# Splitting the probabilities on GpSimd, one copy of both mixing halves, and a new order of every engine's work

**Profile.** One profiled execution on the slowest core, in us unless ns is written; L12 is line 12 of the kernel. 1 busy time (PEld: TensorE's weight loads), 2 busy tenths in 40 slices (PEclk: granted clock), 3 DMA queues, 4 the chain that ended last, 5 costly groups with the idle time before them and its releaser, 6 DMA issues.

```text
span 470.2 us, 23415 instructions; the slowest of 8 cores (461.9 to 470.2 us)
## 1 busy us (share of the span) xinstructions
PE 423.5 (90%) x8870; PEld 322.5 (69%) x8870; DVE 394.8 (84%) x1418; ACT 376.5 (80%) x1476; POOL 287.7 (61%) x438
## 2 busy tenths in 40 slices
PE   7988999999999979889898988898988989898986
PEld 3775567687777757767676766777776767676654
DVE  5775898988899957899998999998999998999823
ACT  3573577979798947989989898989899998989755
POOL 1355887764677744487775768775878755665200
PEclk9787888888888857999999999999999999999999
DMA  7700222231121210222231212401222310000100
GB/s 184 227 3 1 57 60 68 59 115 40 52 66 58 79 68 20 59 59 59 59 123 42 59 58 61 135 29 43 60 59 75 116 31 26 26 27 24 28 2 19
DMA packets 22863, 28.61 MB, mean 61 GB/s; under 512 B 4192, under 2 KB 20960, under 8 KB 22752
## 3 DMA queue, kind: packets, MB, share of 16 engines
q1 hardware_dynamic: 22464, 26.77, 19.3%
q10 hardware_dynamic: 288, 0.33, 0.2%
HBM read 18.24 MB, written 0.20 MB: 39 GB/s over the span
## 4 chain that ended last, share of the span: by engine, by line
PE 60%; ACT 22%; issue 10%; DVE 7%; POOL 0%; ACTq 0%; DVEq 0%
PE PS L648 10%; PE PS L668 9%; PE PS L417 8%; ACT L912 8%; PE PS L554 6%; PE PS L567 6%; PE PS L597 4%; ACT heads L885 4%; PE PS L699 2%; PE PS L582 2%; PE PS L620 2%; ACT pe L860 2%; ACT sq L835 2%; ACT gate L908 2%; PE PS L584 1%
## 5 line engine op out<-in xcount | busy, mean ns | idle before, releaser
L1239 POOL TENSOR_TENSOR rsum<-rt 128x256 f32<-128x256 f32 (+1 forms) x144 | 100.4, 717 | 65.2 <-DVE rt L1075 42.7
L1227 POOL TENSOR_TENSOR sq_lo<-sq 128x256 bf16<-128x256 f32 (+1 forms) x144 | 91.0, 640 | 56.9 <-ACT sq L835 56.2
L860 ACT ACTIVATE pe<-sh,rn 128x64 f32<-128x64 f32 x288 | 96.7, 336 | 1.8
L885 ACT ACTIVATE heads<-PS 64x128 f32<-64x128 f32 (+1 forms) x288 | 75.3, 262 | 19.3 <-PE PS L648 15.3
L554 PE MATMUL PS<-xs,w_qkv 128*128 128x128 bf16 (+1 forms) x864 | 70.2, 222 | 0.0
L835 ACT ACTIVATE sq<-PS 128x256 f32<-128x256 f32 (+1 forms) x144 | 52.9, 368 | 21.0 <-PE PS L554 18.8
L417 PE MATMUL PS<-filler 128*128 128x512 bf16 x164 | 60.8, 424 | 7.4 <-ACT heads L885 5.9
L648 PEld LDWEIGHTS PS<-pT,v_before 32*128 32x128 bf16 x1584 | 43.9, 94 | 33.7 <-issue 24.6
L648 PE MATMUL PS<-pT,v_before 32*128 32x64 bf16 x1584 | 65.4, 192 | 0.7 <-ACT heads L885 0.6
L648 PE MATMUL PS<-pT,v_own 32*128 32x64 bf16 x1584 | 64.0, 191 | 0.0
L1064 DVE STREAM_SHUFFLE partner<-PS 128x256 f32<-128x256 f32 (+1 forms) x144 | 60.8, 422 | 0.0
(11 more groups left out here) (125 smaller groups left out, 940.6 us busy)
## 6 DMA issues: line engine op xcount, KB each, us to landing
w_qkv<-in_w_qkv SPq DMA_DIRECT2D x48, 192.0 KB, 2.9
v_before<-v_own SPq DMA_DIRECT2D x72, 96.0 KB, 2.0
wo<-in_wo SPq DMA_DIRECT2D x6, 512.0 KB, 4.7
w<-in_w SPq DMA_DIRECT2D x6, 384.0 KB, 4.8
v_before<-v_own SPq DMA_DIRECT2D x48, 32.0 KB, 1.9
w<-in_w SPq DMA_DIRECT2D x6, 192.0 KB, 5.7
rot<-in_rot SPq DMA_DIRECT2D x1, 768.0 KB, 6.4
wq_a_sb<-in_wq_a ACTq DMA_DIRECT2D x1, 256.0 KB, 3.6
```

Of the source, the lines that this page charges most:

```text
L860: last = act.activation(pe_[:, n % R3, cols], sh[:, n % R3, cols], ACT.Exp, scale=rn[:, n % R4, 2 * j + h:2 * j + h + 1], accum_out=total[ ...
L885: last = act.activation(dst[:, g:], src[:, g:], ACT.Copy)
L1227: pool.tensor_tensor(pairs_of(sq_lo[:, n % R3, c, :])[:, :, u:], pairs_of(words)[:, :, u:], pairs_of(part(words, HIGH))[:, :, u:], ALU.sub ...
L1239: pool.tensor_tensor(pairs_of(rsum[:, n % R4, c, :])[:, :, u:], turned_by(0), turned_by(1), ALU.add).then_inc(rotsum[c], 1)
```

**Starting point.**

- median of 3 runs: 472.73 us (471.47 to 474.62)
- profiled execution: 472.13 us, span of its slowest core 470.2 us
- spans of the eight cores: 461.9 to 470.2 us
- TensorE matmul (PE) busy: 423.5 us, 90%
- VectorE (DVE) busy: 394.8 us, 84%
- ScalarE (ACT) busy: 376.5 us, 80%
- GpSimd (POOL) busy: 287.7 us, 61%
- chain that ended last: PE 60%, ACT 22%, issue 10%, DVE 7%

**Task.**

```python
x = layernorm(x + sparse_attention(x))            # first block ("_a" in the kernel)
def ffn(x):                                       # second block, 6 layers
    for i in range(6):
        q, k, v = split(shift_tokens(x) @ Wqkv[i])          # 16 heads of 64
        q, k = rotary(l2norm(q) * qs[i]), rotary_inv(l2norm(k) * ks[i])
        sim = where(mask, -big, 8 * q @ k_window.T)         # windows of 32, own and the one before
        x = (softmax(sim) @ v_window) @ Wo[i] + x
        h = layernorm(shift_tokens(x)) * g[i] + b[i]
        a, gate = split(h @ W1[i] + b1[i])
        x = (a * gelu(gate)) @ W2[i] + b2[i] + x
    return x
out = layernorm(x + ffn(x))
```

**Modification.** GpSimd makes the low part of the probabilities, which VectorE made. The two halves of the mixing write disjoint columns of the same two PSUM banks, so that the second half no longer waits for a copy, and `keep_heads` copies both at once into `heads`, which now has the layout chunk, pair, column. The table load for Gelu, the gates and the load back are one call, and each engine's loop has a new order with other lags between stages. Twenty fillers instead of fourteen run at the start. The diff leaves out the renamed semaphores' other waits (`mixed[1]` becomes `mixed`).

```diff
...
 P = 128
 CORES = 8
-START_FILL = 14
+START_FILL = 20
 BATCH, SEQ, DIM = 4, 512, 128
...
         xs = sb("xs", [P, SLOTS])
         xm = sb("xm", [P, 1 + SLOTS])
         keys = sb("keys", [P, PAIRS, WIN + SLOTS])
-        heads = sb("heads", [P, PAIRS, SLOTS])
+        heads = sb("heads", [P, CHUNKS, PAIRS, CHUNK])
         R2, R3, R4 = 2, 3, 4
...
         recips = sem("recips"); normed = sem("normed"); probs = sem("probs"); turned = sem("turned")
         v_proj = sem("v_proj"); v_raw = sem("v_raw"); v_parts = sem("v_parts")
         v_moved = [sem(f"v_moved_{i}") for i in range(V_RING)]
-        mixed = [sem("mixed_01"), sem("mixed_23")]; heads_kept = [sem("heads_kept_01"), sem("heads_kept_23")]
+        half_mixed = sem("half_mixed"); mixed = sem("mixed"); heads_kept = sem("heads_kept")
         f_wo = sem("f_wo"); f_res = sem("f_res"); f_cent = sem("f_cent"); f_sq = sem("f_sq"); f_var = sem("f_var")
         f_ln = sem("f_ln"); f_rstd = sem("f_rstd"); f_xn0 = sem("f_xn0"); f_xn = sem("f_xn"); f_gates = sem("f_gates")
...
                     pe.wait_ge(turned, n + 1)
                     pe.wait_ge(v_moved[n % V_RING], moves(n))
                     if n:
-                        pe.wait_ge(heads_kept[1], n)
+                        pe.wait_ge(heads_kept, n)
                     keep_clock(B_MIX, 2 if n < FILLED else 1)
                 else:
-                    pe.wait_ge(heads_kept[0], n + 1)
+                    pe.wait_ge(half_mixed, n + 1)
                 words = lambda a: a.bitcast(BF16).rearrange("k (c e) -> k c e", e=2)
                 p = words(pT[:, n % R3, :]).rearrange("k (h j o q) e -> k j o e h q", h=2, j=2, o=2)
                 v = (words(v_before[:, n % BEFORE_RING, :]), words(v_own[:, n % V_RING, :]))
...
                                 if s + w == 0:
                                     continue
                                 k = slice(WIN * w, WIN * (w + 1))
-                                last = pe.matmul(PS[:, B_MIX + g, j * 2 * WIN:(j + 1) * 2 * WIN],
+                                out_of = PS[:, B_MIX + g, 0:8 * WIN].rearrange("p (h j a q) -> p h j a q", h=2, j=2, a=2)
+                                last = pe.matmul(out_of[:, :, j, half, :],
                                                  v[side][k, j * P:(j + 1) * P, a], p[k, j, side, b],
                                                  start=(side == 0 and i == 0), stop=(side == 1 and i == 2))
-                last.then_inc(mixed[half], 1)
+                last.then_inc((half_mixed, mixed)[half], 1)
             def out_project(m, qd):
                 l, s = m // CHUNKS, m % CHUNKS
-                for kept in heads_kept:
-                    pe.wait_ge(kept, m * QUADS + qd + 1)
+                pe.wait_ge(heads_kept, m * QUADS + qd + 1)
                 if qd == 0:
                     pe.wait_ge(ff_loaded, 3 * 16 * (l + 1))
...
                     else:
                         pe.wait_ge(a_x, CHUNKS)
                 for hp in (2 * qd, 2 * qd + 1):
-                    last = pe.matmul(PS[:, bank_f(m), columns(s, F_MIX)], wo[:, l % 2, hp, :], heads[:, hp, rest(s)],
+                    last = pe.matmul(PS[:, bank_f(m), columns(s, F_MIX)], wo[:, l % 2, hp, :], heads[:, s, hp, columns(s)],
                                      start=(hp == 0), stop=(hp == PAIRS - 1))
                 if qd == QUADS - 1:
                     last.then_inc(f_wo, 1)
...
                 pe.matmul(PS[:, Z_BANKS[s], Z_VAR], mean_w[:, :], lnt_a[:, 0, tokens(s)], start=True, stop=True).then_inc(z_var, 1)
             for step in STEPS:
+                chunk(step, 4, ln_var)
+                unit(step, 0, values)
+                at_last(step, 1, z_centre, 0)
+                fill(step)
+                unit(step, 1, sum_squares)
+                chunk(step, 2, out_project, 1)
+                unit(step, 2, project, 1)
+                early(step, 5, down)
+                chunk(step, 1, out_project, 0)
+                unit(step, 2, project, 0)
+                fill(step)
+                fill(step)
+                chunk(step, 3, out_project, 3)
+                chunk(step, 2, out_project, 2)
+                unit(step, -3, mix, 0)
+                fill(step)
+                chunk(step, 4, up, 1, f_xn, f_gates)
+                chunk(step, 3, ln_centre)
+                unit(step, 1, spread_norms)
                 norm_a(step + TICK_0)
-                unit(step, 2, project, 0)
-                chunk(step, 4, up, 1, f_xn, f_gates)
-                fill(step)
                 unit(step, -3, mix, 1)
+                unit(step, 0, scores)
                 at_last(step, 2, z_variance, 0)
-                chunk(step, 1, out_project, 0)
-                fill(step)
-                unit(step, 0, scores)
-                chunk(step, 2, out_project, 3)
-                fill(step)
-                unit(step, 1, spread_norms)
-                unit(step, 1, values)
                 early(step, 4, up, 0, f_gate, f_up)
-                chunk(step, 1, out_project, 1)
-                chunk(step, 2, ln_centre)
-                unit(step, -2, mix, 0)
-                unit(step, 2, sum_squares)
-                fill(step)
-                unit(step, 3, project, 1)
-                chunk(step, 2, ln_var)
-                chunk(step, 1, out_project, 2)
-                early(step, 4, down)
-                at_last(step, 1, z_centre, 0)
             keep_clock(B_NORM, 3)
             for m in (LAST - 1, LAST):
                 up(m, 0, f_gate, f_up)
...
                 act.wait_ge(v_proj, n + 1)
                 if n >= V_RING:
-                    act.wait_ge(mixed[1], n - V_RING + 1)
+                    act.wait_ge(mixed, n - V_RING + 1)
                 act.activation(v_own[:, n % V_RING, :], PS[:, B_PROJ, 0:COLS], ACT.Copy).then_inc(v_raw, 1)
-            def keep_heads(n, half):
+            def keep_heads(n):
                 l, s, qd = place(n)
-                act.wait_ge(mixed[half], n + 1)
+                act.wait_ge(mixed, n + 1)
                 if l:
                     act.wait_ge(f_wo, (l - 1) * CHUNKS + s + 1)
                 for h in range(2):
                     f = slice(h * HD, (h + 1) * HD)
-                    src = PS[f, B_MIX:B_MIX + 2, 0:4 * WIN].rearrange("p g (j h q) -> p g j h q", j=2, h=2)[:, :, :, h, :]
-                    at = s * CHUNK + 2 * half * WIN
-                    dst = heads[f, 2 * qd:2 * qd + 2, at:at + 2 * WIN].rearrange("p j (g q) -> p g j q", g=2)
-
-                    g = 0 if s + half else 1
-                    last = act.activation(dst[:, g:], src[:, g:], ACT.Copy)
-                last.then_inc(heads_kept[half], 1)
+                    src = PS[f, B_MIX:B_MIX + 2, 0:8 * WIN].rearrange("p g (h c q) -> p c g h q", h=2, q=WIN)[:, :, :, h, :]
+                    dst = heads[f, s, 2 * qd:2 * qd + 2, :].rearrange("p j (a g q) -> p (j a) g q", a=2, g=2)
+                    last = act.activation(dst, src, ACT.Copy)
+                last.then_inc(heads_kept, 1)
             def ln_square(m):
                 act.wait_ge(f_cent, m + 1)
...
                     last = act.activation(gate_of(m)[:, c, columns(s)], PS[:, bank_f(m), columns(s, c * P)], ACT.Gelu, bias=vec[:, l, b:b + 1])
                 last.then_inc(f_gate, 1)
-            def table(m, name):
-                act.preload_act_table_set(name)
+            def tabled_gates(m):
+
+                act.preload_act_table_set(GELU)
+                gates(m)
+                act.preload_act_table_set(LN_EXP)
             def next_rotary(step, first):
...
                 act.activation(lnt_a[:, 2, tokens(s)], lnt_a[:, 1, tokens(s)], ACT.Exp, scale=-0.5).then_inc(z_rstd, 1)
             for step in STEPS:
+                unit(step, 2, squared, 0)
                 norm_a(step + TICK_0)
+                chunk(step, 5, next_tokens)
+                early(step, 4, tabled_gates)
+                unit(step, -1, exponents)
+                chunk(step, 3, ln_square)
+                at_last(step, 1, z_square, 0)
+                unit(step, -3, keep_heads)
+                chunk(step, 3, ln_log)
+                unit(step, 1, copy_values)
                 chunk(step, 3, ln_rstd)
-                chunk(step, 5, next_tokens)
-                unit(step, -3, keep_heads, 1)
+                next_rotary(step, 4)
                 at_last(step, 2, z_rstds, 0)
-                unit(step, -1, exponents)
-                chunk(step, 2, ln_square)
-                unit(step, 1, copy_values)
-                next_rotary(step, 4)
-                unit(step, -2, keep_heads, 0)
+                unit(step, 2, log_norms)
                 unit(step, 3, squared, 1)
-                chunk(step, 2, ln_log)
-                unit(step, 2, log_norms)
-                unit(step, 3, squared, 0)
                 unit(step, 2, norms)
-                at_last(step, 1, z_square, 0)
-                early(step, 3, table, GELU)
-                early(step, 3, gates)
```

(65 more changed lines are left out.)

**Forecast.** TensorE's waits for VectorE and ScalarE hold the pace; after the change TensorE bounds. Savings of 11 us after 200 us, 1.5 before and 3 in the stretch to 200, about 16 in all: 472.7 - 16 = 457 us, range 444 to 474.

**Effect.** New time over old: 0.9633, so faster.

The changed kernel took 455.75 us (median of 5 runs, 454.11 to 456.21), against 472.73 us before. The ratio is 0.9633, 95% interval 0.9579 to 0.9687. Such ratios use only executions in which no half of the chip runs at a lower granted clock than the other, and where a kernel had too few of them no interval is given. Its profiled execution took 454.11 us, with spans of 441.0 to 452.3 us on the eight cores.

The account below looks back on a forecast made before the run.

Parts of the forecast that it names:

- That TensorE, VectorE and ScalarE are full and TensorE idles only for the others: Middle of the kernel, full clock: of 64 us TensorE busy 57.3, VectorE 60.2, ScalarE 58.1; TensorE's idle 6.7 are waits.
- That VectorE goes from 60.2 to 53.8 us in a stretch of 64, and TensorE becomes the bound: Mid-kernel: moving the probabilities' split takes 6.4 us off VectorE per 64 us; TensorE then bounds at some 58 us.
- That ScalarE gives 0.31 us a unit: ScalarE's copies of the mixing: four at 261 ns (1.04 us) become two at 364 ns (0.73 us) per unit.
- That 3 us go in each stretch of 64 us at full clock, and 1.5 before: Three 64 us stretches after 200 us save 3 us each; before 200 us, at clock 0.8, 1.5 us.
- That 3 us go in the stretch in which this core lost its clock: The stretch to 200 us, where this core lost its clock for a while, gets 3 us shorter.
- That start and tail are about even: Start and tail of the kernel: six more fillers run while loads are awaited, gates go one step later; about even.
- The slower rival: GpSimd's split and later mixing add 0.2 us or more TensorE wait per unit: about 482 us; slower by over 1%: 0.15.

**Why the prediction was right in its time, and wrong in how the parts earn it.**

The forecast was 457 us, with a range of 444 to 474, and 455.75 us was measured. Part of that agreement is luck: two sizes were off in opposite directions.

**The main cause.** The shorter layer belongs to the new order and the two relieved engines together; neither has it alone. One layer of 12 units at full clock, from the layers that nothing disturbed (within 0.2 us or so of the shortest), median over the cores:

| | one layer | TensorE idle in it | VectorE busy in it | ScalarE busy in it | span of a core at full clock | kernel |
|---|---|---|---|---|---|---|
| before | 65.5 us | 6.7 us | 61.1 us | 59.1 us | 457.7 and 456.5 us | 472.7 us; 470.2 and 470.1 in two later sets of 13 executions |
| old order, split on GpSimd | 65.0 | 6.3 | 60.6 | 59.0 | 454.3 | 466.9 |
| old order, split on GpSimd and one copy | 65.2 | 6.6 | 60.1 | 56.4 | 455.8 | 471.2 |
| new order alone | 65.2 | 5.3 | 62.5 | 59.7 | 453.6 | 457.9 (full clock on all cores in 3 of 4 executions) |
| new order, one copy, split on VectorE | 64.3 | 4.5 | 62.1 | 56.0 | 448.7 | 459.1 |
| new order, split on GpSimd, four copies | 64.4 | 4.8 | 60.3 | 59.2 | 449.8 | 460.2 |
| the change | 62.9 | 3.5 | 60.0 | 56.0 | 441.0 | 455.8 |

(TensorE's idle time is from cores whose records are complete. The span at full clock is the median of all cores with a mean clock of 0.99 or more in all executions, 7 to 22 cores; for the kernel before, in each of two sets of 13 executions.) The order alone takes 0.3 us from a layer, the two parts alone 0.3, all together 2.6. The spans of cores at full clock, which leave the clock out of the comparison, say the same: 2 to 3 us for the order or the parts alone, about 16 for both. In the old order the freed time stays idle: ScalarE's busy time in a layer fell by 2.7 us, VectorE's by 1.0, and the layer by 0.3, while TensorE waited longer than before for the single copy (6.9 instead of 3.4 us in 192) and for the tokens of the feed-forward part (5.4 instead of 3.7). In the new order each part alone takes 0.8 or 0.9 us from the layer, the one that relieves ScalarE too, though VectorE is the fullest engine there (62.5 of 65.2 us). So no single engine is the bound. Which of the many moves in the new order matters was not tried.

**That TensorE, VectorE and ScalarE are full and TensorE idles only for the others.** Right in the main. From 200 to 392 us TensorE's largest waits before were 7.9 us for two VectorE operations, 3.9 for ScalarE's copies, and 6.6 for which the profile names nothing and which ended right behind VectorE's transposition in 24 of 26 cases. TensorE's idle time in the stretch of 64 us fell from 6.7 to 3.65 us; the forecast was that half of it goes.

**That VectorE goes from 60.2 to 53.8 us in a stretch of 64, and TensorE becomes the bound.** Wrong, and the step that failed. VectorE stands at 61.1, still more than TensorE's 60.35; in a layer its busy time fell by 1.1 us (61.1 to 60.0), where 12 splits of 0.55 us would be 6.6. In the new order the split on VectorE or off it makes a difference of 2.1 or 2.2 us a layer. A split counts for less than its 0.53 us, as VectorE's operations overlap a little: it adds 0.42 us to the busy time, 5.1 a layer. And the sine products, VectorE's multiplications with both inputs in SBUF, grow when the split moves: 24 a layer at 656 instead of 511 ns are 3.5 us. (The division got 0.4 us a layer shorter.) The timeline of the changed kernel shows them stretched by GpSimd:

```profile
272.08 0.70 DVE L1072 TENSOR_TENSOR rt<-partner,rot 128x256 f32<-128x256 f32 x1
...
273.52 0.90 DVE L1072 TENSOR_TENSOR rt<-partner,rot 128x256 f32<-128x256 f32 x1
```

```profile
271.88 0.62 POOL L1235 TENSOR_TENSOR v_own<-v_own 128x256 bf16<-128x256 f32 x1
272.45 0.91 POOL L1230 TENSOR_TENSOR rsum<-rt 128x256 f32<-128x256 f32 x1
273.32 0.83 POOL L1211 TENSOR_TENSOR w_qkv<-w_qkv 128x384 bf16<-128x384 f32 x1
```

The first starts at 272.08, while GpSimd's operation runs to 272.50, and ends 0.28 us after that; the second starts at 273.52, GpSimd's runs to 274.15, and it ends 0.27 us after that. From 200 to 392 us on this core 42 of 48 sine products of 128x256 started while a GpSimd operation was running and took 735 ns in the mean; the six others took 382. All 49 products of that shape that read PSUM started beside one too, and took 410. The division of the probabilities, whose inputs lie in SBUF too, behaves like the sine product: before the change 639 ns beside GpSimd and 414 without. The Trainium skill, page "SBUF — State Buffer", section "Who interferes with whom", says that a VectorE instruction with two inputs in SBUF contends with a GpSimd instruction that reads SBUF, that this contention is an exclusive lock, and that the order of issue decides who blocks; these rows agree.

**That ScalarE gives 0.31 us a unit.** Right: two copies at 374 ns instead of four at 261 are 0.30 us, and putting four back in the new order cost 1.5 us a layer. That the gain follows from the parts, without a word on the order, was the other half of the failed step: in the old order both parts gave 471.2 us against 470.2.

**That 3 us go in each stretch of 64 us at full clock, and 1.5 before.** Roughly right by the pace: 2.6 us a layer on undisturbed cores, 1.6 to 2.8 on the slowest one, and 1.5 in each of the first two layers, where the clock is at 0.81. There the new order pays nearly as much with one of the parts as with both: with the split back or four copies, layers 1 and 2 on cores with that clock take 65.0 to 66.7 us, after the change 64.9 to 66.2, before mostly 66.7 and 67.7, and with both parts in the old order 67.4 to 68.5. The order without either part was not profiled at that clock. TensorE has the least idle time there (2.8 of 66 us before, 1.3 after), which fits.

**That 3 us go in the stretch in which this core lost its clock.** Undersized: layer 2, in which the pause of 2.69 us falls, took 9.0 us less, 7.5 of them for the pause and the low clock behind it. The forecast's 12.5 us outside that stretch were 9.9, and start and tail cost 0.9: 18 us in all, where the forecast had 15.5. So a pace put too high by 2.6 us and a pause put too low by 6 partly cancel. TensorE most likely paused for its own instructions: a 16 KB packet of the instruction queue, late behind the weight loads, landed 1.5 us before it went on, and a packet landed 1.2 to 1.75 us before the end of each of the ten other pauses of 1 us or more. Pauses of over 1.5 us were seen on 6 of 24 cores in three profiles of the old order and on 1 of 40 in five profiles of the new one, and pauses of over 1 us on 9 and on 1. That the new order keeps them away is suggested by this and not shown; no run was made to separate order and pause.

**That start and tail are about even.** Right: 0.6 and 0.3 us more. Six fillers less made no difference (453.7 us, ratio 0.9636).

**The slower rival, a new wait of 0.2 us a unit for GpSimd's split.** It did not come: TensorE's waits after the change name the transposed probabilities once, 0.7 us in the whole span.

**What to carry to other kernels.**

When three in-order engines are all about 90% busy or more, moving work off one and changing the order are one change: test them together, since each alone may show next to nothing (65.2 us a layer with either, 65.5 before) and both together 62.9. Price an operation moved to GpSimd by what it does to VectorE's operations with two SBUF inputs as well: here about two thirds of the freed time came back as longer sine products (3.5 of 5.1 us a layer). And before a time is credited to the schedule, compare layer by layer, slowest core with slowest core at the same clock, as one pause was worth 7.5 us here. The kernel with the new order alone took 457.9 us, 12 less than before, of which the pace made about 3; the rest goes with a granted clock that was full on all cores in three of four executions and with the absence of pauses.

**What the runs showed of the hardware that was not expected.**

- A pause of TensorE of 2.69 us in the middle of independent matmuls was followed by 12 us at half clock (0.81, then 0.51 and 0.50, then 0.85) and cost 7.5 us. A pause of 1.75 us with a shorter dip (1.00, then 0.80, 0.92 and 1.00 in stretches of 6 us) cost 3.5 us.
- Each of the eleven pauses of 1 us or more that the profile gives to no releaser had a 16 KB packet of the instruction queue landing 1.2 to 1.75 us before its end. On the core with the longest one of the kernel before, that packet, the 22nd, came 7.8 us later than the 22nd on a core without a pause (166.5 and 158.7 us), and behind loads of weights that kept the DMA engines 0.98 busy for 2 us.
- A VectorE operation with both inputs in SBUF that started while GpSimd was working took 735 ns instead of 382 and ended 0.28 us (median) behind GpSimd's operation. One that read PSUM took 410 ns beside the same neighbours.
- The granted clock of the first 170 us differs between cores, also of one die, and between executions: in the profiled ones it was 0.81 from 70 us on on all eight cores before, on two of the four cores of one die after, and on none with the new order alone. At equal code it made 441 to 445 or 451 to 452 us of a core's span.
- At a clock of 0.81 layer 1 of the changed kernel took 64.9 and 65.2 us, and 61.2 to 62.1 on the four cores at full clock all through it: some 5% more at a clock 19% lower. From 70 to 136 us TensorE idled 1.3 us at 0.81 and 3.4 to 4.5 at full clock.
